# Expert weights issued in halves as blocks go through, and token numbers taken one block ahead

## Chip, cores and metric

The kernel runs on one core of a Trainium2 chip. The metric is the time of one execution on the device in microseconds. TensorE is written PE in the rows, VectorE DVE, ScalarE ACT, GpSimd POOL and SyncE SP; SP issues DMAs only.

## What is computed

The input is 32 x 256 rows of 512 floats. A dilated attention keeps every second row, so 4096 tokens of 512 go on to a causal attention with a window of 128, 16 heads and 4 key/value heads. The last step, which the change touches, is a mixture of eight experts of which each token takes two:

```python
logits = xf @ router_w.T
topk_vals, topk_idx = jax.lax.top_k(logits, TOP_K)
topk_weights = jax.nn.softmax(topk_vals, axis=-1)
gate = jax.nn.silu(jnp.einsum('nd,edf->enf', xf, w1))
value = jnp.einsum('nd,edf->enf', xf, w2)
expert_out = jnp.einsum('enf,efd->end', gate * value, w3)
selected = expert_out[topk_idx, tok]
out = jnp.sum(selected * topk_weights[..., None], axis=1)
```

Here xf is the layer norm of the attention's output h, and h + out is the result.

## The kernel before

Three stages follow one another: dilated attention (to about 510 us), causal attention with routing (to about 974 us) and `routed_experts`. While the second stage runs, every token's normalized row, its token number and its eight weights are scattered into `xs_dram`, once for each of its two experts, so that each expert's rows lie together, filled up with pad rows to whole blocks of 128.

`routed_experts` then works through NBLOCK = 71 blocks of 128 rows, expert by expert. Each engine has its own program, and the programs meet only by semaphores; within an engine the order is that of the code. The first four blocks are written out, blocks 4 to 67 (for TAIL = 68) run in a loop unrolled by four, and the rest is written out again. For block b:

- ScalarE issues the load of 128 rows into `xg[b % 4]` three blocks ahead (`load_block`, L1593). It first waits until VectorE has used the weights (`wsel_done`) and GpSimd the token numbers (`idx_out_done`) of the block that had this buffer. Blocks 0 to 3 are loaded by SP.
- TensorE transposes x (L1767); ScalarE (L1597) and VectorE (L1720) split it into a high and a low part; TensorE makes the up products (L1784, 12 matmuls against the high and low halves of w1 and w2); ScalarE applies silu (`gate_of`, L1601), VectorE multiplies (`hidden`, L1724).
- In the next iteration TensorE transposes hidden (L1791), ScalarE copies it (`take_hidden`, L1605), TensorE makes the down product (L1799, `down_full`), and VectorE multiplies by the row's weight into one of two `y` buffers (`weigh`, L1736), after the scatter two blocks before has landed (`added`).
- GpSimd casts the token numbers in column D of `xg` to integers (`idx_out`, L1650) and issues an accumulating scatter of y into `out` (L1661). Blocks 1 to 3 wait until all earlier scatters have landed. Later blocks wait for all but the last one where the block before is of the same expert, and for all where it isn't.

In ScalarE's iteration the order is: `take_hidden(b-1)`, `gate_of(b)`, `take_x(b+1)`, `load_block(b+3)`. In GpSimd's it is: cast of b, scatter of b.

The high and low halves of w1 and w2 (`halves`, 16 transfers of 1 MB) come from `halves_dram` by `load_half` (L800). Those of experts 0 to 3 are loaded in the stage before. SP's program in `routed_experts` waits for them, waits for the tables (`tables_known`, made by some twenty small VectorE instructions, L1687 to L1706), loads the first four blocks, writes four blocks of pad rows, issues the eight halves of experts 4 to 7 one behind the other, and then waits for each expert's two to land (`experts_loaded`, for which TensorE waits before up products of that expert). w3 is loaded before.

In the tables, `last_b[e]` is the number of blocks of experts 0 to e and `col` holds 0, 1, 2, ... .

Of the kernel before, what the change touches and what calls it, by code (L numbers as in the profile page):

```python
# [5 lines left out]
F32, F32R, BF16, U32 = mybir.dt.float32, mybir.dt.float32r, mybir.dt.bfloat16, mybir.dt.uint32  # L6
ACT, ALU, AX = mybir.ActivationFunctionType, mybir.AluOpType, mybir.AxisListType
# [14 lines left out]
NE = 8  # L22
NBLOCK = 2 * T // P + NE - 1
# [775 lines left out]
def load_half(engine, halves, halves_dram, halves_in, e, half):  # L799
    engine.dma_start(halves[:, e, half].rearrange("p (k n) -> p k n", k=KT),  # L800
                     halves_dram[half, e * KT:(e + 1) * KT].rearrange("k p n -> p k n")).then_inc(halves_in[e], 16)
# [708 lines left out]
def routed_experts(nc, logits, r, halves_dram, halves, halves_in, w3, small, xn_dram, xs_dram, pads, out_dram):  # L1510
# [3 lines left out]
    with ctx:  # L1514
        sb = lambda name, shape, dt=F32: ctx.enter_context(nc.sbuf_tensor("d_" + name, shape, dt, side="right"))
# [3 lines left out]
        ident, expert_m8, up_to, slot_base, tok, col, block_at, others_all = (small[n] for n in ("ident", "expert_m8", "up_to", "slot_base", "tok", "col", "block_at", "others_all"))  # L1519
# [4 lines left out]
        prod, last_b, jump = sb("prod", [P, NE, NE]), sb("last_b", [P, NE]), sb("jump", [P, NE])  # L1524
        done, jumps, is_expert = sb("done", EB), sb("jumps", EB), sb("is_expert", EB)
        jumped, rows_at = sb("jumped", [P, NBLOCK]), sb("rows_at", [1, NBLOCK], U32)
        expert_f, expert = sb("expert_f", [P, NBLOCK]), sb("expert", [1, NBLOCK], U32)
        FIRST = [P, 4, NE]
        done_4, jumps_4, fills_4 = sb("done_4", FIRST), sb("jumps_4", FIRST), sb("fills_4", FIRST)
        jumped_4, rows_4, filled_4, left_4, expert_4f = (sb(n, [P, 4]) for n in ("jumped_4", "rows_4", "filled_4", "left_4", "expert_4f"))  # L1530
# [22 lines left out]
        down_full, y_done, added = sem("down_full"), sem("y_done"), [sem(f"added{i}") for i in range(2)]  # L1553
# [5 lines left out]
        @block.sync  # L1559
        def _(sp):  # L1560
            for e in range(4):
                sp.wait_ge(halves_in[e], 2 * 16)
                sp.sem_inc(experts_loaded, 1)
            sp.wait_ge(tables_known, 4)
            for b in range(4):
                at = sp.value_load(rows_4at[0:1, b:b + 1], min_val=0, max_val=NSLOT - P)  # L1566
                landed = sp.value_load(landed_4[0:1, b:b + 1], min_val=1, max_val=2)  # L1567
                sp.wait_ge(r["rows_landed"], landed)
                sp.sem_inc(sp_held, 1)
                sp.dma_start(xg[b], xs_dram[bass.ds(at, P), :]).then_inc(xg_in[b], 16)  # L1570
            for e in range(4):
                at = sp.value_load(pads_at[0:1, e:e + 1], min_val=0, max_val=NE * CAP - P)
                sp.dma_start(xs_dram[bass.ds(at, P), :], pads[2 * P:3 * P, :]).then_inc(r["pads_in"], 16)
            for e in range(4, NE):
                for half in range(2):
                    load_half(sp, halves, halves_dram, halves_in, e, half)
            for e in range(4, NE):
                sp.wait_ge(halves_in[e], 2 * 16)
                sp.sem_inc(experts_loaded, 1)

# [46 lines left out]
        @block.gpsimd  # L1627
        def _(pool):
            expert_weights(pool, r, tok, 8, ())
            for j in range(2, 4):  # L1630
                scatter_rows(pool, r, xs_dram, 8, j, None)
            pool.wait_ge(tables_known, 1)
            for e in range(4, NE):
                at = pool.value_load(pads_at[0:1, e:e + 1], min_val=0, max_val=NE * CAP - P)
                pool.dma_start(xs_dram[bass.ds(at, P), :], pads[2 * P:3 * P, :]).then_inc(r["scattered"][0], 16)
            for j in range(4):
                pool.wait_ge(r["scattered"][j], 32 * 6 + 16 * (NE - 4) if j == 0 else 32 * 8 if j == 1 else 32 * 9)
                pool.sem_inc(pool_held, 1)
            pool.wait_ge(r["pads_in"], 16 * (1 + NE + SPARE + 4))
            pool.sem_inc(pool_held, 1)  # L1640
            pool.sem_inc(r["rows_landed"], 1)
            pool.wait_ge(experts_known, 2)

            def scatter(b, slot, rolled):
                par = slot % 2
                pool.wait_ge(xg_in[slot], 4 * (b - slot) + 16)
                if not isinstance(b, int) or b > 3:
                    pool.wait_ge(added[par], 8 * (b - par) - 16)
                pool.sem_inc(pool_held, 1)
                pool.tensor_copy(idx_out[slot][:], xg[slot][:, D:D + 1]).then_inc(idx_out_done, 1)  # L1650
                landed = pool.value_load(others[0:1, bass.ds(b, 1)], min_val=16, max_val=8 * NBLOCK + 8) if rolled else None
                pool.wait_ge(idx_out_done, b + 1)
                pool.wait_ge(y_done, b + 1)
                if rolled:
                    pool.wait_ge(added[par], 8 * (b - par))
                    pool.wait_ge(added[1 - par], landed)
                elif b > 0:
                    pool.wait_ge(added[par], 16 * (b // 2))
                    pool.wait_ge(added[1 - par], 16 * ((b + 1) // 2))
                pool.sem_inc(pool_held, 1)  # L1660
                pool.indirect_dma_start(out_dram, bass.IndirectOffsetOnAxis(idx_out[slot][:, 0:1], 0), y[par][:], None,  # L1661
                                        compute_op=ALU.add).then_inc(added[par], 16)

            for b in range(4):
                scatter(b, b, False)
            with pool.Fori(1, TAIL // 4) as u:
                for k in range(4):
                    scatter(4 * u + k, k, True)
            for b in range(TAIL, NBLOCK):
                scatter(b, b % 4, True)  # L1670
            for par in range(2):
                pool.wait_ge(added[par], 16 * ((NBLOCK + 1 - par) // 2))

        @block.vector
        def _(dve):
            V = nc.vector
# [4 lines left out]
            def step(instruction):  # L1681
                steps[0] += 1
                instruction.then_inc(r["picked"], 1)
                dve.wait_ge(r["picked"], steps[0])
# [7 lines left out]
            V.tensor_scalar(jump[:], nblk[:], -float(P), float(CAP), ALU.mult, ALU.add)  # L1692
            step(V.tensor_tensor(prod[:], up_to[:], nblk[:].unsqueeze(1).to_broadcast([P, NE, NE]), ALU.mult))
            step(V.tensor_reduce(last_b[:], prod[:], AX.X, ALU.add))
            over_4 = lambda t: t[:].unsqueeze(1).to_broadcast(FIRST)
            step(V.tensor_tensor(done_4[:], over_4(last_b), col[:, 0:4].unsqueeze(2).to_broadcast(FIRST), ALU.is_le))
            V.tensor_tensor(fills_4[:], done_4[:], over_4(r["base_gap"]), ALU.mult)
# [28 lines left out]
            def weigh(b, par, slot):  # L1726

                dve.wait_ge(xg_in[slot], 4 * (b - slot) + 16)
                V.tensor_tensor(wsel[par][:], xg[slot][:, D + 1:XROW], is_expert[:, bass.ds(b, 1), :].rearrange("p b e -> p (b e)"), ALU.mult).then_inc(wsel_done, 1)
                dve.wait_ge(wsel_done, b + 1)  # L1730
                V.tensor_reduce(wg[par][:], wsel[par][:], AX.X, ALU.add).then_inc(wg_done, 1)
                dve.wait_ge(wg_done, b + 1)
                dve.wait_ge(down_full, b + 1)
                if not isinstance(b, int) or b > 1:
                    dve.wait_ge(added[par], 8 * (b - par))
                V.tensor_scalar(y[par][:], bank[6 + par][:], wg[par][:], None, ALU.mult).then_inc(y_done, 1)  # L1736
# [20 lines left out]

        @block.tensor
        def _(pe):
            pe.wait_ge(tables_known, 4)  # L1760

            def transpose_x(b, slot):
# [7 lines left out]
            def expert_of(b):  # L1770
                if isinstance(b, int) and b < 4:
                    return pe.value_load(expert_4[0:1, b:b + 1], min_val=0, max_val=NE - 1)
                return pe.value_load(expert[0:1, bass.ds(b, 1)], min_val=0, max_val=NE - 1)
# [42 lines left out]
            e = None  # L1816
            for b in range(4):
                e = iteration(b, b, True, b > 0, True, e)
            pe.wait_ge(experts_known, 1)
            with pe.Fori(1, TAIL // 4) as u:  # L1820
                e = expert_of(4 * u - 1)
                for k in range(4):
                    e = iteration(4 * u + k, k, True, True, True, e)
            e = expert_of(TAIL - 1)
            for b in range(TAIL, NBLOCK):
                e = iteration(b, b % 4, True, True, b < NBLOCK - 1, e)
# [137 lines left out]
```

## Time and profile before

| | us |
|---|---|
| median of 3 runs | 1374.62 |
| lowest and highest | 1373.54, 1374.99 |
| the profiled execution | 1372.92 |
| its span in the profile | 1371.2 |

Over the span TensorE is busy 95%, VectorE 59%, ScalarE 57%, GpSimd 41%. The DMA engines move 134 GB/s on average; some of their busiest slices are where the third stage begins. In the rows a timeline gives start and duration in us, engine, line, operation, output<-inputs, and in brackets how long the engine had been idle before and what ended that. The landing time of a DMA is from its issue to its last semaphore increment.

### The profile page before, as it was taken

How to read it: one execution, taken by the hardware profiler on the slowest of the kernel's cores; microseconds unless marked ns; L12 is line 12 of the kernel's file. 1: busy time of each engine (PE TensorE's matmuls, PEld its weight loads, DVE VectorE, ACT ScalarE, POOL GpSimd, SP SyncE). 2: the span in 40 equal slices, each digit the busy share in tenths (PEclk: the TensorE clock that was granted, in tenths of full speed). 3: DMA queues.
4: the chain of work that ended last, by engine and by line, in shares of the span. 5: the costliest groups of instructions: out<-in, count | busy, mean ns of one | idle time of the engine just before them, and what ended most of it. 6: DMA issues, size and time to landing. Idle time of an engine off the chain costs nothing. (4 is left out here: it accounts for less than half of the span.)

```text
span 1371.2 us, 33146 instructions
## 1 busy us (share of the span) xinstructions
PE 1306.1 (95%) x10531; PEld 1033.4 (75%) x10532; DVE 813.6 (59%) x1722; ACT 777.4 (57%) x3019; POOL 563.0 (41%) x682
## 2 busy tenths in 40 slices
PE   6999999999999879999999999998489999999997
PEld 5998888988889758777777777776356766666665
DVE  5645555445555558888888888986534343343443
ACT  6767677676676648777777777776112222222221
POOL 2556554544545222324444444445523333333333
PEclk9999999999999989999999999998699999999999
DMA  7143333433223224434443333335896565555564
GB/s 286 43 163 128 124 115 106 131 107 115 92 99 100 90 66 152 153 135 146 162 175 125 138 123 131 131 109 169 293 312 113 103 102 101 105 100 102 107 99 79
DMA packets 82750, 179.25 MB, mean 131 GB/s; under 512 B 11296, under 2 KB 12832, under 8 KB 82080
## 3 DMA queue, kind: packets, MB, share of 16 engines
q1 hardware_dynamic: 49904, 98.87, 21.4%
q0 software_dynamic: 23152, 61.93, 19.3%
q10 hardware_dynamic: 9648, 17.88, 4.8%
q8 instruction: 24, 0.39, 0.1%
q14 instruction: 22, 0.18, 0.0%
HBM read 93.93 MB, written 89.49 MB: 134 GB/s over the span
## 5 line engine op out<-in xcount | busy, mean ns | idle before, releaser
L1661 POOL DMA_INDIRECT out<-d_y,d_idx_out x71 | 110.9, 1562 | 245.2 <-DMA out<-d_y,d_idx_out 168.3
L1071 ACT ACTIVATE b_probs<-ab_bank,b_neg_max 128x128 f32<-128x128 f32 x512 | 182.1, 402 | 31.0 <-DVE b_neg_max L1186 31.0
L266 ACT ACTIVATE a_probs<-ab_bank,a_neg_max 128x64 f32<-128x64 f32 x512 | 153.2, 414 | 76.5 <-DVE a_neg_max L363 76.5
L1784 PE MATMUL d_bank<-halves,d_xg_T_hi 128*128 x568 | 185.9, 408 | 2.3 <-DVE d_xg_T_lo L1720 2.3
L456 PE MATMUL ab_bank<-a_x_hi,wqkv_hi 128*128 128x256 f32 x512 | 144.6, 282 | 12.3 <-DVE wqkv_lo L315 9.8
L456 PE MATMUL ab_bank<-a_x_hi,wqkv_lo 128*128 128x256 f32 x512 | 144.3, 282 | 0.0
L456 PE MATMUL ab_bank<-a_x_lo,wqkv_hi 128*128 128x256 f32 x512 | 144.2, 282 | 0.0
L1724 DVE TENSOR_TENSOR d_hidden<-d_gate,d_bank 128x256 f32<-128x256 f32 x71 | 29.9, 421 | 189.6 <-ACT d_gate L1601 189.6
L266 ACT ACTIVATION_READ_ACCUMULATOR a_probs<-ab_bank,a_neg_max 128x1 f32 x512 | 139.6, 307 | 0.0
L1799 PE MATMUL d_bank<-weights_arena,d_hidden_T 128*128 x284 | 135.7, 601 | 3.7 <-ACT d_hidden_T L1605 3.7
L259 ACT ACTIVATE a_k_blk<-ab_bank,a_bqk_sb 32x256 f32<-32x256 f32 x256 | 119.5, 467 | 32.7 <-PE ab_bank L456 29.5
L954 POOL TENSOR_TENSOR b_rstd<-b_var,b_minus_half 128x1 f32<-128x1 f32 x63 | 35.3, 560 | 248.0 <-DVE b_var L1145 216.1
L1071 ACT ACTIVATION_READ_ACCUMULATOR b_probs<-ab_bank,b_neg_max 128x1 f32 x512 | 123.8, 242 | 0.0
L321 DVE COPY a_probs_T<-ab_bank 128x512 f32<-128x512 f32 x62 | 39.9, 685 | 135.2 <-PE ab_bank L487 135.2
L1784 PEld LDWEIGHTS d_bank<-halves,d_xg_T_hi 128*128 128x128 f32 x568 | 102.4, 190 | 22.4 <-issue 3.0
L1601 ACT ACTIVATE d_gate<-d_bank 128x256 f32<-128x256 f32 x71 | 27.3, 384 | 153.1 <-PE d_bank L1784 153.1
L1784 PE MATMUL d_bank<-halves,d_xg_T_lo 128*128 x284 | 112.5, 396 | 0.0
L456 PEld LDWEIGHTS ab_bank<-a_x_hi,wqkv_hi 128*128 128x128 f32 x512 | 97.7, 191 | 12.7 <-issue 12.2
L456 PEld LDWEIGHTS ab_bank<-a_x_lo,wqkv_hi 128*128 128x128 f32 x512 | 97.7, 191 | 0.6
L456 PEld LDWEIGHTS ab_bank<-a_x_hi,wqkv_lo 128*128 128x128 f32 x512 | 97.7, 191 | 0.0
L1605 ACT COPY d_hidden_T<-d_bank 128x256 f32<-128x256 f32 x71 | 26.5, 373 | 125.4 <-PE d_bank L1791 103.5
L1078 ACT COPY b_probs_T<-ab_bank 128x512 f32<-128x512 f32 x128 | 65.8, 600 | 48.1 <-PE ab_bank L1382 48.1
(242 smaller groups left out, 3450.2 us busy)
## 6 DMA issues: line engine op xcount, KB each, us to landing
r_xrows<-xs_dram ACTq DMA_DIRECT2D x67, 260.5 KB, 2.8
halves<-halves_dram SPq DMA_DIRECT2D x16, 1024.0 KB, 12.7
a_x_raw<-x_pairs SPq DMA_DIRECT2D x16, 512.0 KB, 4.1
weights_arena<-w POOLq DMA_DIRECT2D x32, 256.0 KB, 3.3
h_dram<-h_out SPq DMA_DIRECT2D x32, 256.0 KB, 2.0
next_h<-h_dram SPq DMA_DIRECT2D x32, 256.0 KB, 2.7
h1b_dram<-h1b_out SPq DMA_DIRECT2D x32, 256.0 KB, 4.1
halves_dram<-chunk_hi POOLq DMA_DIRECT2D x32, 256.0 KB, 2.3
```

The lines of the kernel that those rows point to most:

```text
L259: last = nc.scalar.activation(k_blk[r, :, ft, h % 2, :], src.rearrange("p (s k) -> p s k", s=4), ACT.Identity, bias=bqk_sb[r, 4 + ft:5 + ft])
L266: last = nc.scalar.activation(probs[a][:, h, :], bank[2 * a + i][:, (h % 8) * SEG:(h % 8 + 1) * SEG], ACT.Exp, bias=neg_max[a][:, h:h + 1] ...
L321: nc.vector.tensor_copy(probs_T[:, 4 * i:4 * i + 4, :].rearrange("p h q -> p (h q)"), bank[4 + i][:]).then_inc(pT_taken, 1)
L456: last = nc.tensor.matmul(dst, w[:, kt, e:e + P], x[:, kt, :], start=n == 0, stop=n == 3 * KT - 1)
L954: pool.tensor_tensor(out[:], var[:], minus_half[:], ALU.pow).then_inc(done, 1)
L1071: last = nc.scalar.activation(probs[:, g, j, :], bank[g][:, j * P:(j + 1) * P], ACT.Exp, bias=neg_max[:, h:h + 1], accum_out=sums[:, h:h + 1])
L1078: nc.scalar.copy(probs_T[:, g, :], bank[g][:]).then_inc(pT_taken, 1)
L1601: nc.scalar.activation(gate[par][:], bank[2 + par][:, 0:PAIR], ACT.Silu).then_inc(gate_done, 1)
L1661: pool.indirect_dma_start(out_dram, bass.IndirectOffsetOnAxis(idx_out[slot][:, 0:1], 0), y[par][:], None, compute_op=ALU.add).then_inc(add ...
L1724: V.tensor_tensor(hidden[par][:], gate[par][:], bank[2 + par][:, PAIR:2 * PAIR], ALU.mult).then_inc(hidden_done, 1)
L1784: last = nc.tensor.matmul(bank[2 + par][:], x[:, kt], w, start=n == 0, stop=n == 3 * KT - 1)
L1799: last = nc.tensor.matmul(bank[6 + par][:], hidden_T[:, ft], w3[:, bass.ds(e * EXP3 + ft * D, D)], start=ft == 0, stop=ft == 1)
```

## The change

SP no longer issues the eight halves of experts 4 to 7 in a row. Before each it waits until `down_full` has reached a number that VectorE writes into a new 1x8 table, `half_after`: the smaller of 3, 5, ..., 17 and `last_b[3]`, plus 1. TensorE increments `down_full` once before its first block, so VectorE waits for one more (b + 2) before y. SP waits for an expert's two halves to land right behind their issue, not after all eight.

GpSimd's cast is split off as `take_numbers`. Block 0's is done first, and `scatter(b)` begins with the cast of block b + 1. Its waits are those that it had.

```diff
+        half_after = sb("half_after", [1, 8], U32)
...
             for e in range(4, NE):
                 for half in range(2):
+                    k = 2 * (e - 4) + half
+                    through = sp.value_load(half_after[0:1, k:k + 1], min_val=1, max_val=NBLOCK + 1)
+                    sp.wait_ge(down_full, through)
+                    sp.sem_inc(sp_held, 1)
                     load_half(sp, halves, halves_dram, halves_in, e, half)
-            for e in range(4, NE):
                 sp.wait_ge(halves_in[e], 2 * 16)
                 sp.sem_inc(experts_loaded, 1)
...
-            def scatter(b, slot, rolled):
-                par = slot % 2
+            def take_numbers(b, slot):
                 pool.wait_ge(xg_in[slot], 4 * (b - slot) + 16)
                 if not isinstance(b, int) or b > 3:
-                    pool.wait_ge(added[par], 8 * (b - par) - 16)
+                    pool.wait_ge(added[slot % 2], 8 * (b - slot % 2) - 16)
                 pool.sem_inc(pool_held, 1)
                 pool.tensor_copy(idx_out[slot][:], xg[slot][:, D:D + 1]).then_inc(idx_out_done, 1)
+
+            def scatter(b, slot, rolled):
+
+                par = slot % 2
+                if not isinstance(b, int) or b < NBLOCK - 1:
+                    take_numbers(b + 1, (slot + 1) % 4)
                 landed = pool.value_load(others[0:1, bass.ds(b, 1)], min_val=16, max_val=8 * NBLOCK + 8) if rolled else None
...
+            take_numbers(0, 0)
             for b in range(4):
                 scatter(b, b, False)
...
             step(V.tensor_reduce(last_b[:], prod[:], AX.X, ALU.add))
+            V.tensor_scalar(half_after[:], col[0:1, 3:19:2], last_b[0:1, 3:4], 1.0, ALU.min, ALU.add)
...
-                dve.wait_ge(down_full, b + 1)
+                dve.wait_ge(down_full, b + 2)
...
         def _(pe):
+            pe.sem_inc(down_full, 1)
             pe.wait_ge(tables_known, 4)
```

## Rows read from the trace of the kernel before

**Rows 1.** The page, part 1: busy time by engine, share of the span.

```profile
PE 1306.1 (95%) x10531; PEld 1033.4 (75%) x10532; DVE 813.6 (59%) x1722; ACT 777.4 (57%) x3019; POOL 563.0 (41%) x682
```

**Rows 2.** The chain that ended last, in order of time: start, us, what.

```profile
999.40 8.36 DMA out<-d_y,d_idx_out
1008.71 9.57 DMA out<-d_y,d_idx_out
```

**Rows 3.** Timeline, TensorE: first up products of blocks 1, 4, 5, 6, 8, 70.

```profile
992.45 0.73 PE L1784 MATMUL d_bank<-halves,d_xg_T_hi 128*128 x2 [0.66 <-DVE d_xg_T_lo L1720]
...
1007.97 0.71 PE L1784 MATMUL d_bank<-halves,d_xg_T_hi 128*128 x2
...
1013.79 0.71 PE L1784 MATMUL d_bank<-halves,d_xg_T_hi 128*128 x2
...
1025.94 1.15 PE L1784 MATMUL d_bank<-halves,d_xg_T_hi 128*128 x2
...
1036.73 0.71 PE L1784 MATMUL d_bank<-halves,d_xg_T_hi 128*128 x2
...
1357.06 0.71 PE L1784 MATMUL d_bank<-halves,d_xg_T_hi 128*128 x2
```

**Rows 4.** By tile, `halves`: landing of its 16 loads on SP's queue.

```profile
DMA to landing us min/median/max: 5.2/12.7/17.9
```

**Rows 5.** By line, L1661: landing of the 71 scatters of results.

```profile
DMA to landing us min/median/max: 4.4/4.7/9.6
```

**Rows 6.** By line, L1593: landing of the 67 loads of x rows by ScalarE.

```profile
DMA to landing us min/median/max: 2.5/2.8/7.9
```

**Rows 7.** Busy by stretch: us, then PE, PEld, DVE, ACT, POOL, PEclk, DMA, GB/s.

```profile
1000.00:1005.00 5.00, 5.00 (x23) 3.41 (x23) 2.10 (x5) 1.34 (x3) 1.26 (x2) 1.00 1.06 386
...
1060.00:1100.00 40.00, 40.00 (x172) 27.50 (x171) 16.76 (x40) 10.75 (x24) 13.12 (x16) 1.00 0.59 100
```

**Rows 8.** Timeline, 992 to 1021 us: SP's halves, GpSimd's casts 2 and 3, y3.

```profile
992.46 18.14 SPq L800 DMA_DIRECT2D halves<-halves_dram  x8
...
1009.75 0.74 POOL L1650 CAST d_idx_out<-r_xrows 128x1 uint32<-128x1 f32 x1
...
1018.30 0.75 DVE L1736 TENSOR_SCALAR d_y<-d_bank,d_wg 128x512 f32<-128x512 f32 x1 [4.94 <-DMA out<-d_y,d_idx_out]
...
1020.18 0.78 POOL L1650 CAST d_idx_out<-r_xrows 128x1 uint32<-128x1 f32 x1
```

**Rows 9.** Waits, 985 to 1035 us: us in total, times, longest.

```profile
ACT d_hidden_T L1605 <- POOL d_idx_out L1650: 19.5, 3, 9.2
```

**Rows 10.** DMA queues, 1010 to 1020 us: packets, MB, share of 16 engines.

```profile
q1 hardware_dynamic: 1584, 3.15, 84.1%
```

**Rows 11.** The page, part 5: busy, mean ns of one, idle before it.

```profile
L1661 POOL DMA_INDIRECT out<-d_y,d_idx_out x71 | 110.9, 1562 | 245.2 <-DMA out<-d_y,d_idx_out 168.3
```

**Rows 12.** Timeline, 1031 to 1040 us: load of block 9 to its transposes, hidden.

```profile
1031.59 0.34 ACTq L1593 DMA_DIRECT2D r_xrows<-xs_dram  x1
...
1035.05 0.42 DVE L1724 TENSOR_TENSOR d_hidden<-d_gate,d_bank 128x256 f32<-128x256 f32 x1 [2.63 <-ACT d_gate L1601]
...
1036.59 0.38 PE L1791 MATMUL d_bank<-small_ident,d_hidden 128*128 128x128 f32 x2
...
1039.61 0.60 PE L1767 MATMUL d_bank<-small_ident,r_xrows 128*128 128x128 f32 x4
```

**Rows 13.** Timeline, the end: last cast, last y, last scatter.

```profile
1364.44 0.77 POOL L1650 CAST d_idx_out<-r_xrows 128x1 uint32<-128x1 f32 x1
1364.66 0.75 DVE L1736 TENSOR_SCALAR d_y<-d_bank,d_wg 128x512 f32<-128x512 f32 x1 [1.73 <-PE d_bank L1799]
1366.20 1.57 POOL L1661 DMA_INDIRECT out<-d_y,d_idx_out  x1 [0.99 <-DVE d_y L1736]
```

**Rows 14.** Timeline, VectorE, the tables: an instruction without a wait, and the last.

```profile
976.48 0.18 DVE L1698 TENSOR_TENSOR d_jumps<-d_done,d_jump 128x32 f32<-128x32 f32 x1
...
977.80 0.49 DVE L1706 CAST d_expert<-d_expert_4f 1x4 uint32<-1x4 f32 x1
```

More of the change, by code:

```diff
@@ L1642, in _ @@
             pool.wait_ge(experts_known, 2)
+            def take_numbers(b, slot):
+                pool.wait_ge(xg_in[slot], 4 * (b - slot) + 16)
+                if not isinstance(b, int) or b > 3:
+                    pool.wait_ge(added[slot % 2], 8 * (b - slot % 2) - 16)
+                pool.sem_inc(pool_held, 1)
+                pool.tensor_copy(idx_out[slot][:], xg[slot][:, D:D + 1]).then_inc(idx_out_done, 1)
             def scatter(b, slot, rolled):
                 par = slot % 2
-                pool.wait_ge(xg_in[slot], 4 * (b - slot) + 16)
-                if not isinstance(b, int) or b > 3:
-                    pool.wait_ge(added[par], 8 * (b - par) - 16)
-                pool.sem_inc(pool_held, 1)
-                pool.tensor_copy(idx_out[slot][:], xg[slot][:, D:D + 1]).then_inc(idx_out_done, 1)
+                if not isinstance(b, int) or b < NBLOCK - 1:
+                    take_numbers(b + 1, (slot + 1) % 4)
                 landed = pool.value_load(others[0:1, bass.ds(b, 1)], min_val=16, max_val=8 * NBLOCK + 8) if rolled else None
```

## The prediction

> **What bounds the kernel now.** I read the busy rows first, then the chain of work that ended last, then the waits of the one stretch in which the chain leaves TensorE, and the timelines there. TensorE is busy 95% of 1371.2 us [rows 1]. In the expert stage, from about 980 us, the reader is to see a stage limited by TensorE at one block every 5.167 us: block 8 begins its up products at 1036.73 and block 70 at 1357.06, 320.33 us for 62 blocks [rows 3]. Only between 999 and 1022 us does the chain run mostly through something else, two scatters of results of 8.36 and 9.57 us [rows 2].
>
> What that costs is read from the starts of the up products. Block 4 begins at 1007.97, block 5 at 1013.79, block 6 at 1025.94, block 8 at 1036.73 [rows 3]. Four blocks take 28.76 us where 4 x 5.167 = 20.67 would do: **8.09 us are lost**, nearly all at block 6. That is all that a new order of queues can win here, for blocks 1 to 4 already follow at (1007.97 - 992.45)/3 = 5.17 us.
>
> Why they are lost is a chain of three things. SP puts eight transfers of 1 MB, for experts 4 to 7, in its queue from 992.46 on [rows 8], and the 16 DMA engines are full (share 1.06 at 1000 to 1005 us, against 0.59 later [rows 7]). In that crowd a scatter lands after up to 9.6 us instead of 4.7 [rows 5], a load of x rows after up to 7.9 instead of 2.8 [rows 6]. GpSimd holds its cast of token numbers for block b behind scatter b-1, which in blocks 1 to 3 waits for every earlier scatter to land. So the casts of blocks 2 and 3 come at 1009.75 and 1020.18 [rows 8], ScalarE's loads of blocks 6 and 7 wait for them, and `take_hidden` stands behind these loads in ScalarE's queue: three waits on the cast, 19.5 us together, the longest 9.2 [rows 9]. VectorE, too, waits 4.94 us for scatter 1 before it may write y of block 3 [rows 8].
>
> **Part 1: halves one by one.** Each of the eight loads now waits for a count of down products: min(blocks of the first four experts, 3 + 2k) + 1, against a semaphore that starts at 1. For k = 0 that is after the third down product, for k = 1 after the fifth, up to the seventeenth. 71 blocks belong to 8 experts, the first four have around 35, so the minimum doesn't act. Down product 2 ends just before block 4's up products, so the loads go out near 1008, 1018.3, ... 1080.3, one per 10.33 us. Behind the waiting SP instruction only the other halves are queued; the pads and the first four x loads go before. The last half lands by 1080.3 + 17.9 (the longest landing [rows 4]) = 1098 us, and expert 4 is wanted about block 35, at 992.45 + 34 x 5.167 = 1168 us: 70 us in hand. What a load costs the stream beside it: in 1010 to 1020 us SP's queue moved 3.15 MB for 84.1% of the engines' time [rows 10], so 1.05 MB is 2.8 us of all engines, 0.27 of each interval. On top of 0.59 that makes 0.86: no overload. Traffic itself doesn't slow TensorE: it is busy all 5.00 us at clock 1.00 with the DMA engines full [rows 7].
>
> **Part 2: token numbers one block ahead.** The cast of b+1 now stands before scatter b, that is, behind scatter b-1 instead of scatter b. Two casts of 0.78 us [rows 8] stand ahead of the first scatter. GpSimd is idle 245.2/71 = 3.5 us before each scatter [rows 11], so the order costs nothing later; at the first it may cost scatter 0 up to 0.78 us once, a landing with slack. The cast needs x of b+1, loaded two blocks before, and scatter b-3. ScalarE's load of block b+3 then finds its number ready one block sooner.
>
> **Both together.** I walk the serial scatters. Scatter 0 goes at 999.4 [rows 2] and lands after a quiet 4.7 us at 1004.1. The next goes 0.8 us after its last condition (y at 1364.66 takes 0.75, its scatter is at 1366.20: 0.79 [rows 13]). Scatter 1: 1004.9 to 1009.6. Scatter 2: 1010.4 to 1015.1. Scatter 3: 1015.9 to 1020.6. y of block b is wanted about when block b+2 begins (y3 at 1018.30 - 4.94 = 1013.36, block 5 at 1013.79), so y4 at 1018.3, needing scatter 2, and y5 at 1023.5, needing scatter 3: in time by 3.2 and 2.9 us. Beyond, y(b) has 10.33 - 0.75 - 0.79 = 8.8 us from the issue of scatter b-2. If y comes late, VectorE has 2.63 us before `hidden` becomes late, and TensorE another 1.1 (hidden ends at 1035.47, its transposes run at 1036.59): 3.7 us of cover. A load of x rows has 8.0 us (issued 1031.59, transposed 1039.61) [rows 12]. Quiet values leave no stall, and the full 8.09 us are taken.
>
> The unknown is a scatter with one half in flight; no row shows it. From below 4.4 us, as quiet; from above 9.6, as with eight in the queue [rows 5]. With 8.4 to 9.6 us for scatters 2 and 3, scatter 2 lands at 1018.8 to 1020.0, scatter 3 at 1028.0 to 1030.4, y5 is 4.5 to 6.9 us late, and after 3.7 of cover 0.8 to 3.2 us are stall. I take the quiet end: a half has landed in 5.2 us where it found room [rows 4] and is then gone for half of each interval. A cost below zero is excluded, since TensorE sets the pace.
>
> One rule speaks against this. The Trainium skill, "DMA: Bandwidth & Descriptors", Queues, rings and completion order, says that each DMA engine takes the queues that have work in turn, a packet at a time. By that rule one half in flight slows a scatter as much as eight do, for as long as it lasts, and the sum would give back about 1 us. The trace agrees so far that a full SP queue about doubles a scatter and doesn't hold it until the queue is empty.
>
> **Small terms.** One VectorE instruction of 1x8 is added ahead of the tables for which SP waits. Nothing waits for it; from below nothing, the nearest rows are `jumps` with 0.18 us and from above the cast of 0.49 [rows 14]. I take +0.15. Register loads and waits on an idle SP cost nothing, nor does TensorE's one increment while it waits for the tables. At the end the last cast (1364.44, 0.77 us) is already hidden under y70, which ends at 1365.41 [rows 13]: nothing.
>
> **Sum:** -8.09 + 0.15 = -7.9 us. The profiled execution took 1372.92 us, 1.70 under the median of 1374.62; it would take 1365.0, and the median becomes 1374.62 - 7.9 = **1366.7 us**.
>
> **Rivals.**
> A, my forecast, with at most 1 us given back: 1365.7 to 1367.7. For: every wait of the stretch hangs on the cast or on a slow landing, and the parts act on both. Chance 0.74.
> B, part of it comes back as stalls at blocks 6 to 9, as the first two halves still meet the serial scatters (0.8 to 3.2 us), and a change of expert, where a scatter waits for the one before, may meet a half: 9.6 + 0.8 against 5.17 per block makes y late by up to 6.0 us, 2.3 after the cover. Back 1 to 5 us: 1367.7 to 1371.7. Against: a half alone is short. Chance 0.14.
> C, no change: something other than the halves slowed the first scatters, or the upper ends come together, 3.2 + 2 x 2.3 = 7.8 us for the two changes of expert up to block 17: 1374.5. Against: scatters are quick for the rest of the stage, at a median of 4.7. Chance 0.07.
> D, slower: loads of x rows between 1008 and 1090 us outlast their 8.0 us. Place: from ScalarE's load to the next transposes on TensorE. Price: each us beyond, once per half, is 8 us; slower than before from (7.9 + 2.7)/8 = 1.3 us beyond, a landing of 9.3 us. At 10 us: 1366.7 + 16 = 1382.7. Against: the worst landing beside eight halves is 7.9. Chance 0.05.
>
> **Range and chances.** The three runs spread by about 0.7 us to each side. 1365.0 to 1370.6 holds A and most of B, a little over 8 in 10. 0.2% is 2.7 us, about what a measurement here can tell from no change. Faster by more: A and nearly all of B, 0.87. Within: C and the rest of B, 0.08. Slower: D, 0.05.
>
> **What would show it.** Right: no `d_hidden_T` waiting for `d_idx_out`; halves issued near 1008, 1018, ...; scatters 0 and 1 landing in about 4.7 us; up products 5.17 us apart from block 1 on, block 8 near 1028.8; the chain pure TensorE from 992 us. Wrong: gaps of TensorE just behind a half (B), scatter 0 still at 8 us (C), TensorE waiting for `r_xrows` (D), or tables more than 0.5 us later.

## The result and the profile after

The changed kernel took 1364.66 us (median of four, 1362.78 to 1365.02), the kernel before 1374.80 beside it (1373.54 to 1376.37). The ratio is 0.9924, with a 95% interval of 0.9911 to 0.9936: faster by 10.1 us. The forecast was 1366.7 us, faster by 7.9, in a range of 1365.0 to 1370.6. The direction is right; the time lies 0.34 us below the range, so the range was wrong.

The profiled execution took 1364.83 us with a span of 1363.1 us. The busy rows of the page, to be put beside [rows 1]:

```profile
PE 1302.9 (96%) x10531; PEld 1033.8 (76%) x10532; DVE 814.5 (60%) x1723; ACT 776.2 (57%) x3019; POOL 562.4 (41%) x682
```

TensorE's timeline of the changed kernel, the first up products of blocks 1, 4, 5, 6, 8, 9 and 70 (start, us, engine, line, operation), answers to [rows 3]:

```profile
994.22 0.73 PE L1796 MATMUL d_bank<-halves,d_xg_T_hi 128*128 x2 [0.66 <-DVE d_xg_T_lo L1731]
...
1009.67 0.48 PE L1796 MATMUL d_bank<-halves,d_xg_T_hi 128*128 x1
...
1014.82 0.48 PE L1796 MATMUL d_bank<-halves,d_xg_T_hi 128*128 x1
...
1019.95 0.48 PE L1796 MATMUL d_bank<-halves,d_xg_T_hi 128*128 x1
...
1030.31 0.49 PE L1796 MATMUL d_bank<-halves,d_xg_T_hi 128*128 x1
...
1035.50 0.47 PE L1796 MATMUL d_bank<-halves,d_xg_T_hi 128*128 x1
...
1348.73 0.48 PE L1796 MATMUL d_bank<-halves,d_xg_T_hi 128*128 x1
```

The reader is to see two things. The holes at blocks 5 and 6 are gone: from block 1 to block 8 it is 36.09 us, against 1036.73 - 992.45 = 44.28 before. And blocks 8 to 70, where nothing was meant to change, take 318.42 us instead of 320.33: one block every **5.136 us instead of 5.167** (5.135 over the last 50). This time from the first up product of one block to that of the next is called the block period below. The 8.1 us between the two profiled spans add up as follows: +1.77 up to block 1 (the earlier stages; block 1 began anywhere from 992.45 to 995.87 us in the 16 programs profiled for this study), -8.19 from block 1 to 8, -1.91 from block 8 to 70, +0.24 behind it. The profiled execution of before was a quick one, 1.9 us under its median; that is why the spans differ by 8.1 and the medians by 10.1.

The other steps can be read off a few rows of the changed kernel. GpSimd's timeline (scatters 0 to 3) and VectorE's y of block 5:

```profile
1001.18 1.66 POOL L1670 DMA_INDIRECT out<-d_y,d_idx_out  x1 [1.35 <-DVE d_y L1747]
...
1006.74 1.58 POOL L1670 DMA_INDIRECT out<-d_y,d_idx_out  x1 [3.70 <-DMA out<-d_y,d_idx_out]
...
1012.22 1.57 POOL L1670 DMA_INDIRECT out<-d_y,d_idx_out  x1 [3.70 <-DMA out<-d_y,d_idx_out]
...
1019.41 1.55 POOL L1670 DMA_INDIRECT out<-d_y,d_idx_out  x1 [5.42 <-DMA out<-d_y,d_idx_out]
...
1028.49 0.75 DVE L1747 TENSOR_SCALAR d_y<-d_bank,d_wg 128x512 f32<-128x512 f32 x1 [3.48 <-DMA out<-d_y,d_idx_out]
```

SP's queue over 1005 to 1100 us, and the waits of 1000 to 1363 us on the cast and on scatters (us in total, times, longest), answering to [rows 8] and [rows 9]:

```profile
1009.80 72.40 SPq L800 DMA_DIRECT2D halves<-halves_dram  x8
```

```profile
DVE d_y L1747 <- DMA out<-d_y,d_idx_out: 8.9, 3, 3.5
...
ACT d_hidden_T L1609 <- POOL d_idx_out L1653: 1.8, 1, 1.8
```

The halves go out over 72 us instead of 18, the first just after down product 2. Scatters 0 and 1 land in 4.8 and 4.7 us (the next goes 0.8 us after a landing: 1006.74 - 0.8 - 1001.18), as walked in the forecast. Scatter 2, beside the first half, takes 6.4 us. Scatter 3, beside the second, takes 9.1: y5 begins when it has landed, at 1028.49, after VectorE has waited 3.48 us. That is near the upper end of the forecast's bounds, not the quiet end it took. The cover of 3.7 us absorbs the wait: block 8 comes 0.09 us late and block 9 another 0.05, 0.14 us in all. VectorE's three waits for a scatter (8.9 us together) reach TensorE nowhere else, and neither does the one wait for a cast that is left, 1.8 us at block 12 (TensorE's blocks stay 5.12 to 5.14 us apart there). So the pacing doesn't make the scatters quick as a whole: of scatters 2 to 16, twelve take from 5.9 to 9.0 us from issue to landing, against three (8.4, 9.6 and 6.2) in the whole expert stage of before. It keeps scatters 0 and 1 quick. From block 4 on a scatter no longer waits for the one before it unless the expert changes, and a y has the 8.8 us in hand that the forecast worked out.

### The profile page after: what moved, and what is told of

Same layout as the page of the kernel before. It is cut to its first block and busy times, and to the rows that moved or that the text cites. A ratio compares the mean times of both kernels' runs of the same rounds, so it can differ in the third digit from the quotient of the medians.

```text
span 1363.1 us, 33180 instructions
## 1 busy us (share of the span) xinstructions
PE 1302.9 (96%) x10531; PEld 1033.8 (76%) x10532; DVE 814.5 (60%) x1723; ACT 776.2 (57%) x3019; POOL 562.4 (41%) x682
## 5 line engine op out<-in xcount | busy, mean ns | idle before, releaser
L456 PE MATMUL ab_bank<-a_x_hi,wqkv_hi 128*128 128x256 f32 x512 | 145.0, 283 | 12.6 <-DVE wqkv_lo L315 10.1
L456 PEld LDWEIGHTS ab_bank<-a_x_hi,wqkv_hi 128*128 128x128 f32 x512 | 98.0, 191 | 13.0 <-issue 12.4
```

What stands on the lines that cost most here:

```text
L456: last = nc.tensor.matmul(dst, w[:, kt, e:e + P], x[:, kt, :], start=n == 0, stop=n == 3 * KT - 1)
```

## Experiments: where the 2 us come from

The block period wasn't in the forecast at all, so it came first. Two things besides the new order could have shortened it: the table `half_after`, which moves every tile reserved behind it in SBUF by 32 bytes, and TensorE's extra increment, which moves its instructions by one place. Each was put alone into the kernel before.

e1, the table reserved and unused:

```diff
+        half_after = sb("half_after", [1, 8], U32)
```

> The kernel before with the 1x8 table half_after reserved in SBUF and used by nobody, so every tile reserved behind it sits 32 bytes away. Theory address: the shorter block period of the changed kernel (5.135 against 5.167 us) comes from where the tiles lie; it shows here too, 5.135, and the time falls by 70 x 0.031 = 2.2 us, ratio 0.9984. Theory program (one instruction more in TensorE's program) and theory phase (the timing after an undisturbed start): period stays 5.167, ratio 1.000. All expect the 8 us of stalls at blocks 5 to 7 to stay.

Measured: ratio 0.9981 (0.9971 to 0.9990), which is 1.4 to 4.0 us; the medians are 1373.07 and 1374.85 us. Its period over the last 50 blocks is 5.135 us.

e2, the increment:

```diff
+            pe.sem_inc(down_full, 1)
...
-                dve.wait_ge(down_full, b + 1)
+                dve.wait_ge(down_full, b + 2)
```

> The kernel before with TensorE's one increment of down_full before the first block, and VectorE waiting for one more; nothing else. Theory program: TensorE's instructions lie one place further, period 5.135 and ratio 0.9984. Theories address and phase: period 5.167, ratio 1.000. The stalls stay under all.

Measured: ratio 0.9993 (0.9984 to 1.0003), period 5.167 us. The address theory holds, the other two fall: e1 has the whole crowd and all its stalls (the table at the end of the experiments has them), and still the short period, and e2 has the increment and the long one. The starts of blocks 20 and 70 in e1's timeline of TensorE, 256.76 us for 50 blocks:

```profile
1103.11 0.48 PE L1785 MATMUL d_bank<-halves,d_xg_T_hi 128*128 x1
...
1359.87 0.48 PE L1785 MATMUL d_bank<-halves,d_xg_T_hi 128*128 x1
```

e5 is the mirror image: the changed kernel with all tiles back in their old places.

```diff
-        half_after = sb("half_after", [1, 8], U32)
...
         y = [sb(f"y{i}", [P, D]) for i in range(2)]
+        half_after = sb("half_after", [1, 8], U32)
```

> The changed kernel with the 1x8 table reserved last, so that all working tiles lie where they lay in the kernel before, at an odd multiple of 32 bytes. Theory address: the block period returns to 5.167 us and the time is 70 x 0.031 = 2.2 us above the changed kernel: 1366.8 us, ratio 0.9942. That is what the change is worth without the accident. If the shift were not what shortens the period: 5.135 and 1364.7 us.

Measured: 1368.39 us, ratio 0.9951 (0.9934 to 0.9967). The period is back at 5.167 and the holes stay closed. The same two blocks in its timeline, 258.33 us apart:

```profile
1093.25 0.48 PE L1796 MATMUL d_bank<-halves,d_xg_T_hi 128*128 x1
...
1351.58 0.48 PE L1796 MATMUL d_bank<-halves,d_xg_T_hi 128*128 x1
```

So the new order of work alone is worth 6.5 us in these runs (4.5 to 9.1 by the interval; the forecast said 7.9 with nothing else in it), and the place of the tiles 70 x 0.031 = 2.2 us. The two make 8.7 of the 10.1 us; e5 is 1.6 us above the 1366.8 expected of it, which its interval covers and nothing here explains.

Which tiles, and which places? e7 and e8 move parts of them in the kernel before, e6 moves all by 64 bytes:

```diff
+        spare0 = sb("spare0", [1, 8], U32)
         xg_T_hi, xg_T_lo = sb("xg_T_hi", [P, KT, P], F32R), sb("xg_T_lo", [P, KT, P], F32R)
+        spare1 = sb("spare1", [1, 8], U32)
```

(e7; e8 has only `spare1`, e6 only a table of 64 bytes where `half_after` was in e1.)

> The kernel before with 32 unused bytes in front of xg_T_hi and 32 behind xg_T_lo: only the two tiles that TensorE loads as weights of the up products lie at a multiple of 64 bytes. Theory weights: they are what counts, period 5.135 us. Rival, the tiles of the other engines count by disturbing TensorE: 5.167.

> The counterpart: 32 unused bytes behind xg_T_lo alone, so gate, hidden, hidden_T and y lie at a multiple of 64 bytes and the x tiles don't. Theory weights: 5.167 us. Rival of the other engines' tiles: 5.135.

> The kernel before with 64 unused bytes in front of the working tiles instead of 32. Theory multiple of 64: the tiles stay at an odd multiple of 32 bytes, so the period stays 5.167 us. Rival, any move away from the old place helps: 5.135.

Measured periods: e7 5.128 us, e8 5.167, e6 5.177, each read from one profiled execution, the only one of its program (the three took 1372.39, 1376.14 and 1374.56 us). Blocks 20 and 70 of e7, 256.41 us apart, and of e8, 258.33:

```profile
1099.88 0.70 PE L1786 MATMUL d_bank<-halves,d_xg_T_hi 128*128 x2
...
1356.29 0.71 PE L1786 MATMUL d_bank<-halves,d_xg_T_hi 128*128 x2
```

```profile
1101.78 0.71 PE L1785 MATMUL d_bank<-halves,d_xg_T_hi 128*128 x2
...
1360.11 0.71 PE L1785 MATMUL d_bank<-halves,d_xg_T_hi 128*128 x2
```

The two x tiles, which TensorE loads as weights for the up products, are what counts. Moving them isn't enough, they must come to the right place. At this point a multiple of 64 bytes looked like the rule, so e10 put every tile of 1 KB or more per partition on one, in all three stages, by a helper around each reservation:

```diff
+def aligned(nc, name, shape, dt, side="left"):
+    size = int(np.prod(shape[1:])) * (2 if dt == BF16 else 4)
+    start = (nc.sbuf_base + 31) // 32 * 32 if side == "left" else (nc.sbuf_top - size) // 32 * 32
+    gap = start % 64 if size >= 1024 else 0
...
+            stack.enter_context(nc.sbuf_tensor(f"spare{PADS[0]}", [P, gap // 4], F32, side=side))
```

> The changed kernel with every tile of 1 KB or more per partition at a multiple of 64 bytes, in the two attention stages too, where all lie at an odd multiple of 32 now. Theory multiple of 64: matmuls of the two attention stages get up to 1.3% shorter as the up products did; 1536 matmuls of 282 ns and those of the second stage, some 900 us of TensorE, give 2 to 10 us: 1355 to 1363 us, ratio 0.986 to 0.991. Rival: only matmuls over 512 columns in a row on a full TensorE gain, the attention stages wait elsewhere: 1364.7 us, ratio 0.9925.

Measured: 1371.55 us, ratio 0.9972 (0.9962 to 0.9982), period 5.177. This refutes the rule and both expectations: a sweeping alignment made the kernel 6.9 us slower than the changed one (the two intervals of the ratio lie well apart). 70 x 0.042 = 2.9 us of that are the expert stage. In its profiled execution block 1 began at 995.87 us, latest of all, 1.65 later than in the changed kernel; what makes up the rest isn't explained. The last four runs move the x tiles of the changed kernel by 32, 64, 128 and 256 bytes (`spare = sb("spare", [1, 8], U32)` in front of them, with 8, 16, 32 or 64 words). Each was executed once, with the profiler:

> The changed kernel with 32 unused bytes in front of the x tiles: xg_T_hi at 32 past a multiple of 256 bytes, where e6_pad_64 had it. If the place of the x tiles alone sets the period: 5.177 us as there. If it is their distance to something else that moved in e6 as well, another value.

> The changed kernel with 64 unused bytes in front: xg_T_hi at a multiple of 256 bytes. Theory that multiples of 64 are good: 5.135 us. If the quick place is one among several offsets within 256 bytes, this one isn't it: 5.15 to 5.18.

> The changed kernel with 128 unused bytes in front: xg_T_hi at 192 past a multiple of 256, as in e10_all_aligned. Theory of the offset within 128 bytes: 5.135 us, as without the bytes. Theory of the offset within 256 bytes: 5.177 as in e10.

> The changed kernel with 256 unused bytes in front. Theories of the offset within 128 and within 256 bytes: 5.135 us. If neither holds: another value, between 5.13 and 5.18.

The start of `xg_T_hi`, as the build places it, is given within 256 bytes; the period is that of the last 50 blocks:

| start of `xg_T_hi` mod 256 | programs | period, us |
|---|---|---|
| 0 | e12 | 5.163 |
| 32 | e6, e11 | 5.177, 5.177 |
| 64 | after, e1, e3, e9, e14 | 5.135 each |
| 64, tiles behind it moved 32 bytes more | e7 | 5.128 |
| 96 | before, e2, e4, e5, e8 | 5.167 each |
| 192 | e10, e13 | 5.177, 5.176 |

e11 to e14 took 1366.68, 1366.36, 1367.03 and 1364.90 us: the one with the short period is the quickest, by 1.5 to 2.1 us. The offset within 128 bytes is refuted (64 and 192 differ). That within 256 fits every program, but only e14 tests it: it lies 256 bytes from the changed kernel and has its period, while each of the other offsets was tried at a single address. So a period of 256 bytes is likely and not settled. The spread of 0.05 us a block is 3.5 us in 71 blocks, 0.25% of the kernel. Why the place matters isn't shown: nothing in the trace tells what collides, or whether anything does. What the records do show is where it sits: from its third matmul on, an up product follows the one before after 0.233 us with the tiles at 96 and after 0.230 at 64 (means over 59 blocks). From the first to the twelfth it is 2.644 and 2.612 us, which is the whole difference of the periods; transposes and down products keep their times.

## Experiments: what closed the holes

e3 is part 1 alone, e4 part 2 alone. e3:

```diff
+                    through = sp.value_load(half_after[0:1, k:k + 1], min_val=1, max_val=NBLOCK + 1)
+                    sp.wait_ge(down_full, through)
+                    sp.sem_inc(sp_held, 1)
                     load_half(sp, halves, halves_dram, halves_in, e, half)
```

(with the table, the increment and the wait for each expert's two halves right behind their issue, as in the change; `scatter` as before)

> Part 1 alone: the halves one by one, with half_after and the increment; the casts of token numbers stay behind the scatter before. My theory: the crowd of eight transfers is the root, so scatters 0 and 1 land in about 4.8 us, a cast is late by at most 1.3 us against a cover of 2 or more, and the time is that of the changed kernel within 1 us: ratio 0.992 to 0.993. Rival: the place of the cast is the cause, and ScalarE goes on waiting for it behind every slow scatter: 3 us or more of stalls remain, ratio 0.995 or more. Theories address, program and phase all expect a period of 5.135 here.

Measured: 1364.69 us, ratio 0.9923 (0.9906 to 0.9939), the changed kernel's time. Blocks 1 to 8 take 37.06 us, 1.1 above seven periods. ScalarE waits for the cast once, and the down product behind that wait starts 0.8 us late, in the one block that is 6.19 us long instead of 5.135: this is the 1.1. The wait, of 985 to 1035 us:

```profile
ACT d_hidden_T L1609 <- POOL d_idx_out L1654: 4.8, 1, 4.8
```

e4:

```diff
+                if not isinstance(b, int) or b < NBLOCK - 1:
+                    take_numbers(b + 1, (slot + 1) % 4)
...
+            take_numbers(0, 0)
```

> Part 2 alone: token numbers one block ahead, the eight halves still issued in a row, no half_after and no increment. My theory: ScalarE no longer waits for the cast, but scatters still take 8.4 and 9.6 us, so y of blocks 3 to 5 comes 5 to 6 us late against 3.7 us of cover: 3 to 4 us of stalls remain of 8.1, and the time falls by 4 to 5 us, ratio 0.9965. Rival: the casts alone were the cause, all 8 us go, ratio 0.994. Period: 5.167 under address and program; under phase it can be 5.135.

Measured: ratio 0.9981 (0.9971 to 0.9991), 1372.87 us. Both numbers of the expectation were too kind: in its profile 7.4 us of stalls remain (blocks 1 to 8 take 43.53 us, seven periods are 36.17). Its waits of 985 to 1035 us:

```profile
DVE d_y L1742 <- DMA out<-d_y,d_idx_out: 13.9, 3, 7.0
...
ACT d_hidden_T L1605 <- POOL d_idx_out L1649: 8.4, 2, 6.0
```

The wait for the cast is less than half of the 19.5 us before, and VectorE's wait for scatters has grown from 4.9 to 13.9. One block ahead isn't far enough when scatters take 9 us: the cast of block 3 still stands behind scatter 1, which waits for scatter 0. And the cover of 3.7 us is one for all: what y3 has used, y4 no longer finds, and I had counted it for each.

e9 asks whether the crowd does harm wherever it comes. Only the first half waits for its down product, the other seven follow at once:

```diff
-                    through = sp.value_load(half_after[0:1, k:k + 1], min_val=1, max_val=NBLOCK + 1)
-                    sp.wait_ge(down_full, through)
-                    sp.sem_inc(sp_held, 1)
+                    if k == 0:
+                        through = sp.value_load(half_after[0:1, k:k + 1], min_val=1, max_val=NBLOCK + 1)
+                        sp.wait_ge(down_full, through)
+                        sp.sem_inc(sp_held, 1)
```

> The changed kernel, but only the first half waits (for the third down product); the other seven follow it at once, so that the crowd of 8 MB comes back, 17 us later than in the kernel before, with the casts one block ahead. My theory: the crowd is the root, scatters 2, 3 and 4 take 8 to 10 us and y comes late by more than the 3.7 us of cover: 4 to 8 us of stalls at blocks 6 to 9, 1369 to 1373 us, ratio 0.996 to 0.999. Rival: only the start of the stage was sensitive (pads, the first loads), and a crowd from 1009 us on is harmless: 1364.7 us, ratio 0.9925.

Measured: 1367.47 us, ratio 0.9939 (0.9918 to 0.9961). That lies between the two expectations, and the interval takes in the ratio of the changed kernel, so the time alone decides nothing; the profile does. Its timelines of SP and VectorE (y5):

```profile
1009.69 20.70 SPq L800 DMA_DIRECT2D halves<-halves_dram  x8
```

```profile
1030.50 0.75 DVE L1749 TENSOR_SCALAR d_y<-d_bank,d_wg 128x512 f32<-128x512 f32 x1 [5.63 <-DMA out<-d_y,d_idx_out]
```

Blocks 7, 8 and 9 begin at 1024.95, 1032.32 and 1039.06: two steps of 7.37 and 6.74 us where 5.135 would do, 3.8 us lost. The crowd does harm here too, at the blocks behind the slow scatters: scatter 2 takes 9.1 us from issue to landing instead of 6.3, so y5 is 5.63 us late instead of 3.48, beyond the cover of 3.7. It is a little less than the 4 to 8 us expected. That this is because scatters 0 and 1 were through before it fits the rows (4.9 and 4.6 us from issue to landing), and no run tests it by itself.

What the stage lost between block 1 and block 8, above seven of its own periods:

| program | halves | casts | lost, us |
|---|---|---|---|
| before | in a row, from 992 us | behind the scatter before | 8.1 |
| e2, e6, e7, e8 | the same | the same | 9.1, 7.9, 8.5, 8.3 |
| e1 | the same | the same | 12.4 |
| e4 | the same | one block ahead | 7.4 |
| e9 (to block 9) | in a row, from 1010 us | one block ahead | 3.8 |
| e3 | one by one | behind the scatter before | 1.1 |
| after, e5 | one by one | one block ahead | 0.14, 0.2 |
| e10 to e14 | the same | the same | 0.02, 0.3, 0.3, 0.02, 0.2 |

Six executions with the old order lost 7.9 to 12.4 us, so the 8.1 of the profile that I read was a usual value near the low end. No version of the study beats the changed kernel. The 5.128 us of e7 wasn't tried with the new order; it would be 70 x 0.007 = 0.5 us, less than a measurement here can tell.

## Why the prediction was wrong, point by point

- **The holes.** Forecast 8.09 us won, measured 44.28 - 36.09 = 8.19, of which 7 x 0.031 = 0.22 is the period: 7.97. Right in place and size.
- **The step that failed** is the sum, "-8.09 + 0.15 = -7.9 us". It has no term for the block period, which the forecast took over as 5.167 us for the changed kernel too. Among the small terms I counted `half_after` as one VectorE instruction and not as 32 bytes in front of every working tile. e1 and e5 show that these bytes are worth 0.031 us a block, 70 x 0.031 = 2.2 us; the missing 10.1 - 7.9 = 2.2 us are this term. The bound beside it, that 8.09 us are all that a new order of queues can win, held: with the tiles in their old places, e5 closes the holes and wins 6.5 us. The lower end of the range allowed nothing below the sum but the noise of the runs, so it missed too.
- **The root.** I put the loss down to the crowd and the cast together, and changed both. e3 shows that the crowd was the root and its pacing is all that pays: part 2 adds nothing that 1364.66 against 1364.69 us can show. It takes 1 us of stall out of one profile.
- **A scatter beside one half.** I took the quiet end, 4.7 us; measured 6.4 and 9.1, the second at the upper end, so this choice was wrong. It cost almost nothing: in the forecast's own working for that end y5 was to be 4.5 to 6.9 us late, with 0.8 to 3.2 us of stall. Since scatter 2 was quicker than in it, y5 was 3.48 us late, inside the cover of 3.7. The rule weighed there was the better guide for the scatter. The Trainium skill, "DMA: Bandwidth & Descriptors", Queues, rings and completion order, says that each DMA engine takes the queues that have work in turn, a packet at a time. By that rule one half slows a scatter as much as eight do, for as long as it lasts. The trace agrees for scatter 3: 9.1 us beside one half, 8.36 and 9.57 beside eight [rows 2]. The stall that the forecast drew from it, about 1 us, was 0.14.
- **The signs named.** Halves go out one by one from 1009.80, the first two scatters land in 4.8 and 4.7 us, and the chain is TensorE from block 1 on, but for 0.2% of it, as said. Two are missed: one `d_hidden_T` still waits for `d_idx_out` (1.8 us, at no cost), and block 8 is at 1030.31 instead of 1028.8, as block 1 began 1.77 us later.
- **The cover** of 2.63 and 1.1 us held as worked out: y5 3.48 us late moved block 8 by 0.09.
- **Overload and x loads** (rivals B and D). No load of x rows that ScalarE issued took over 6.3 us against 8.0 in hand. The DMA share from 1060 to 1100 us was 0.80. The forecast's 0.86 is for a full interval of 10.33 us with a half; three halves in 40 us make 0.59 + 3 x 2.8/40 = 0.80, as measured. Rival B's second place, a late y further on, shows in e10, e11 and e13: in e11 a y is 3.80 us late and block 12 begins 5.54 us after block 11, 0.37 more than its period. Row of the changed kernel by stretch, as in [rows 7]:

```profile
1060.00:1100.00 40.00, 40.00 (x172) 27.85 (x171) 16.35 (x39) 9.85 (x23) 13.42 (x16) 1.00 0.80 185
```

- **The added VectorE instruction** was to cost 0.15 us. It begins at 977.89 and the next at 978.03, 0.14 us later; but from the first instruction of the tables to the start of the last it is 3.30 us, as before (3.29). So the term was 0.01 us.
- **The end.** The last scatter is issued 0.79 us after y has ended (1357.83 after 1356.29 + 0.75), as before.

## What to carry to other kernels

Bulk loads that are wanted late should be paced by the consumer's progress, not issued as soon as their space is free: 8 MB in a row cost this kernel some 8 us through small transfers for which two engines wait, and spread over 72 us they cost 0.14. What counted was that the crowd no longer met the first blocks, where each scatter waits for the one before; the scatters after them were slower than before the change, at no cost. A new tile, however small, moves all those reserved behind it; where TensorE sets the pace, compare its steady period before and after as its own term, and leave room in the range for it in both directions. Slack is spent once: when several late events follow one another, walk them in a row instead of holding each against the whole cover.

## What the runs showed of the hardware that was not expected

- The pace of the up products depends on where their x tiles lie in SBUF. By the start within 256 bytes it was 5.135 us a block at 64, 5.163 at 0, 5.167 at 96, 5.177 at 32 and at 192. A multiple of 64 bytes isn't the rule, and aligning everything to it made the kernel slower.
- One transfer of 1 MB in flight stretches an accumulating scatter of 128 rows from 4.7 to as much as 9.1 us, about as far as eight queued ones do (8.4 and 9.6). With the eight paced one by one, twelve scatters were slow instead of three, and TensorE lost 0.14 us instead of 8.1.
